# A graph layer with a routed feed-forward on one core: the opening, the turning of the weights, the clearing of the sums and the block loop rearranged

**Profile.** One profiled execution on the slowest core, in us unless ns is written; L12 is line 12 of the kernel. 1 busy time (PEld: TensorE's weight loads), 2 busy tenths in 40 slices (PEclk: granted clock), 3 DMA queues, 4 the chain that ended last, 5 costly groups with the idle time before them and its releaser, 6 DMA issues.

```text
span 2206.0 us, 39017 instructions
## 1 busy us (share of the span) xinstructions
PE 1657.4 (75%) x5334; PEld 974.9 (44%) x5334; DVE 1522.3 (69%) x3303; ACT 1178.9 (53%) x3433; POOL 1385.9 (63%) x1447
## 2 busy tenths in 40 slices
PE   4566666766666666666667899999999998888267
PEld 1233332333333333333333455555555546777167
DVE  6453565655666655655656899999999985777546
ACT  6464655656566656556566655555555543333034
POOL 3275777777777777777777577777777750000256
PEclk6588988889888888899888999999999998999589
DMA  6559655555555555555555566667666671015043
GB/s 190 177 154 223 174 148 157 149 151 156 147 153 149 156 153 155 152 153 154 154 154 159 160 204 199 204 205 195 203 197 205 206 161 45 29 37 94 34 135 86
DMA packets 294571, 337.39 MB, mean 153 GB/s; under 512 B 112856, under 2 KB 249196, under 8 KB 294155
## 3 DMA queue, kind: packets, MB, share of 16 engines
q0 software_dynamic: 66288, 176.71, 26.4%
q1 hardware_dynamic: 220322, 147.59, 25.1%
q10 hardware_dynamic: 7926, 12.72, 2.1%
HBM read 257.06 MB, written 84.04 MB: 155 GB/s over the span
## 4 chain that ended last, share of the span: by engine, by line
PE 32%; issue 23%; POOL 21%; DMA 10%; DVE 9%; ACT 1%; DVEq 1%; POOLq 1%; SPq 1%; ACTq 0%
PE ps L1239 16%; POOL X L490 11%; PE ps L1240 8%; POOL rows_by_src L499 8%; DMA X<-h_rows,X 3%; DMA rows_by_src<-X,slot_to 2%; DMA X<-to_table 2%; PE ps L1264 1%; PE ps L1322 1%; PE ps L1333 1%; POOL rows_by_expert L549 1%; PE ps L1341 1%; DVE X L1009 1%; DMA arena<-in_dst_dram 1%; DVE arena L960 1%
## 5 line engine op out<-in xcount | busy, mean ns | idle before, releaser
L1239 PE MATMUL ps<-X,PROH 128*128 128x512 f32 x1760 | 1018.6, 663 | 415.2 <-DVE PROH L931 414.0
L490 POOL DMA_INDIRECT X<-h_rows,X x880 | 847.1, 963 | 353.8 <-issue 214.5
L946 DVE TENSOR_TENSOR arena<-arena,ps 128x769 f32 x880 | 835.4, 949 | 27.1 <-PE ps L1240 25.6
L612 ACT ACTIVATE PROH<-dist,ones_m 128x128 f32<-128x128 f32 x880 | 353.4, 402 | 587.8 <-PE ps L1240 555.7
L931 DVE TENSOR_TENSOR PROH<-X 128x256 f32<-128x256 f32 x880 | 376.2, 428 | 396.9 <-DMA X<-h_rows,X 296.9
L1239 PEld LDWEIGHTS ps<-X,PROH 128*128 128x128 f32 x1760 | 344.7, 208 | 553.9 <-DVE PROH L931 507.5
L1240 PEld LDWEIGHTS ps<-PROH 128*128 128x128 f32 x1760 | 360.3, 205 | 478.5 <-issue 478.5
L1240 PE MATMUL ps<-PROH 128*128 128x257 f32 x1760 | 561.9, 403 | 0.0
L499 POOL DMA_INDIRECT rows_by_src<-X,slot_to x416 | 421.6, 1014 | 143.3 <-issue 119.8
L609 ACT ACTIVATE dist<-iota_f,key_blk 128x128 f32<-128x128 f32 x440 | 176.6, 401 | 14.4
L609 ACT ACTIVATE dist<-iota_f,X 128x128 f32<-128x128 f32 x440 | 170.7, 388 | 0.8 <-DMA X<-rows_by_src 0.8
(11 more groups left out here) (219 smaller groups left out, 972.8 us busy)
## 6 DMA issues: line engine op xcount, KB each, us to landing
X<-rows_by_src SPq DMA_DIRECT2D x440, 129.0 KB
X<-in_edge_attr_dram SPq DMA_DIRECT2D x440, 128.0 KB, 2.2
X<-h_rows,X POOLq DMA_INDIRECT x880, 3.1
rows_by_expert<-rows ACTq DMA_DIRECT2D x1, 7252.0 KB, 49.0
arena<-rows_by_expert SPq DMA_DIRECT2D x14, 518.0 KB, 4.0
X<-to_table SPq DMA_DIRECT2D x440, 3.0 KB
rows_by_src<-X,slot_to POOLq DMA_INDIRECT x416, 2.9
rows_by_src<-w_gnn SPq DMA_DIRECT2D x1, 3225.0 KB, 15.0
```

Source lines behind the costliest of these rows:

```text
L490: g.indirect_dma_start(out=Xv[:, u, at_:at_ + D], out_offset=None, in_=table_rows[:, :], in_offset=bass.IndirectOffsetOnAxis(ap=Xi[:, u, 2 ...
L612: a.activation(OHv[:, u % RING, :], dist[:, (u % 2) * P:(u % 2 + 1) * P], ACT.Relu, scale=-1.0, bias=ones_m[:, 0:1]).then_inc(oh_ready, 1)
L946: v.tensor_tensor(sums, sums, ps[u % RING][:, 0:SW], ALU.add).then_inc(summed, 1)
L1239: nc.tensor.matmul(acc[:, 0:512], OHv[:, u % RING, :], Xv[:, u, 0:2 * D], start=True, stop=True)
```

**Timings so far.**

| what | value |
|---|---|
| median of 3 runs | 2213.19 us (2211.0 to 2214.06) |
| profiled execution: own time, span | 2207.79 us, 2206.0 us |
| PE, DVE busy | 1657.4 us (75%), 1522.3 us (69%) |
| ACT, POOL busy | 1178.9 us (53%), 1385.9 us (63%) |
| chain that ended last: PE, issue, POOL, DMA, DVE | 32%, 23%, 21%, 10%, 9% |

**Reference program.**

```python
h = layernorm(x)
raw(i) = concat([h[i], edge, h[i] + edge, h[i] * edge])          # 1024 wide
agg = segment_sum(raw(dst) @ W_fwd.T + b_fwd, src) + segment_sum(raw(src) @ W_back.T + b_back, dst)
y = leaky_relu(agg / max(count, 1)) + h
x = x + layernorm(y) * gamma + beta
z = layernorm(x)
e = argmax(z @ router_w.T + router_b)                            # one of 32 experts for each node
x = x + relu(relu(z @ w1[e] + b1[e]) @ w2[e] + b2[e])
```

**Modification.**

- Opening: the loads of the keys change order, and the shifted keys are loaded ahead of `x`. The running counts' high and low bfloat16 parts lie in rows 0 to 24 and 32 to 56 of one tile, so that one matmul adds both: a block's ranks take two matmuls in place of three, and the first four blocks' ranks come ahead of the tile sums. Of the 25 row statistics, 7 come before the counts; the other 18, their aggregation, the scales and the tile tables stand between the rank maxima. `h` is stored in four parts.
- The weights are loaded after ScalarE's first group, and their six pieces are turned one by one between groups 4 to 9, through two PSUM banks.
- The second half of the sums is cleared block by block in groups 12 to 36, no longer five blocks at a time in groups 8 to 32.
- Block loop: the router's weights are turned in its fourth turn, no longer ahead of it; the copy of the second set of transposed sums (`ST[:, 1]`) goes from VectorE to ScalarE, and ScalarE's square root of `r_stat` goes to the end of the turn.

```diff
-            for i, k in ((FROM, src), (TO, dst)):
+            for i, k in ((TO, dst), (FROM, src)):
                 sp.dma_start(keys[0:RP, i * RC:(i + 1) * RC],
...
-        pre_hi = carve(RC, BF16)
-        pre_lo = carve(RC, BF16)
+        parts = carve(RC + 1, BF16)
...
@@ ScalarE
+                if (b + 1) % H_PART == 0:
+                    b0 = b + 1 - H_PART
+                    a.wait_ge(h_rows, b + 1)
+                    a.dma_start(h_dram[0:(NBLK - 1) * P, :].rearrange("(p b) d -> p (b d)", p=P)[:, b0 * D:(b + 1) * D],
+                                h_sb[:, b0 * D:(b + 1) * D]).then_inc(h_out, 16)
...
-            with a.Fori(0, W_GROUP) as k:
+            a.wait_ge(flag_ready, 1)
+            keyed(0)
+            a.wait_ge(h_out, 64)
+            wr = w_raw.rearrange("p (d o i) -> p d o i", d=2, o=2)
+            for i, w in ((TO, w_fwd), (FROM, w_back)):
+                a.dma_start(wr[:, i], w.rearrange("(o p) i -> p o i", p=P)).then_inc(w_in, 16)
+            with a.Fori(1, W_GROUP) as k:
                 keyed(k)
...
             for i in range(6):
                 a.wait_ge(wt_ready, i + 1)
-                a.activation(w_gnn[:, i * 2 * D:(i + 1) * 2 * D], banks[i % 4], ACT.Copy).then_inc(wt_read, 1)
+                a.activation(w_gnn[:, i * 2 * D:(i + 1) * 2 * D], banks[2 + i % 2], ACT.Copy).then_inc(wt_read, 1)
+                with a.Fori(W_GROUP + i, W_GROUP + i + 1) as k:
+                    keyed(k)
...
+                if has(i, 1):
+                    a.wait_ge(sT_ready[1], i + 1)
+                    a.activation(ST[:, 1], ps[1][:, 0:6 * P].rearrange("p (k n) -> p k n", k=6),
+                                 ACT.Copy).then_inc(st_copied[1], 1)
...
@@ VectorE
             for b in range(NBLK):
                 v.wait_ge(rank_ready, b + 1)
                 if b:
                     v.wait_ge(rank_read, b)
                 v.tensor_tensor(po, po, rank_ps[b % RPS], ALU.max).then_inc(rank_read, 1)
+                if b < 6:
+                    statistics(7 + 3 * b, 10 + 3 * b)
+                elif b == 6:
+                    aggregated()
+                elif b == 8:
+                    scales()
+                elif b == 14:
+                    tables()
...
-                    for i in range(NBLK // 5):
-                        v.memset(arena[:, FROM_AT + 5 * i * SW:FROM_AT + 5 * (i + 1) * SW], 0.0).then_inc(zeroed, 1)
-                        with v.Fori(FIRST_ZERO + 5 * i, FIRST_ZERO + 5 * (i + 1)) as k:
-                            sums_of(d, k, False)
+                    with v.Fori(FIRST_ZERO, FIRST_ZERO + NBLK) as k:
+                        v.tensor_copy(arena[:, bass.ds((k - FIRST_ZERO) * SW + FROM_AT, SW)],
+                                      zero_c.broadcast_to([P, SW])).then_inc(zeroed, 1)
+                        sums_of(d, k, False)
...
-                if has(i, 0):
-                    v.wait_ge(sT_ready[1], i + 2)
-                    v.tensor_copy(ST[:, 1], ps[1][:, 0:6 * P].rearrange("p (k n) -> p k n", k=6)).then_inc(st_copied[1], 1)
...
@@ TensorE
+            def ranks(b0, b1):
+                for b in range(b0, b1):
+                    if b >= RPS:
+                        pe.wait_ge(rank_read, b - RPS + 1)
+                    r_ps = rank_ps[b % RPS]
+                    pick = both_h[0:KR, b:b + 1].broadcast_to([KR, RP])
+                    nc.tensor.matmul(r_ps, lower_h[0:RP, 0:RP], member[0:RP, b * RC:(b + 1) * RC], start=True, stop=False)
+                    nc.tensor.matmul(r_ps, pick, parts[0:KR, 0:RC], start=False, stop=True).then_inc(rank_ready, 1)
+
+            ranks(0, RPS)
             pe.wait_ge(past_ready, 1)
...
             tiles(0, W_GROUP)
-            weights_turned()
-            tiles(W_GROUP, 2 * GROUPS)
+            pe.wait_ge(w_in, 32)
+            for i in range(6):
+                weights_turned(i)
+                tiles(W_GROUP + i, W_GROUP + i + 1)
+            tiles(W_GROUP + 6, 2 * GROUPS)
...
             for i in range(DEPTH):
+                if i == 3:
+                    router_turned()
+                if i == DEPTH - 1:
+                    pe.wait_ge(rwT_copied, 1)
                 turn(i)
```

More of the change, by code:

```diff
@@ L21 @@
 BIG = 131072.0
-FIRST_ZERO = 8
+FIRST_ZERO = 12
 W_GROUP = 4
@@ L42 @@
 NONE = -1048576.0
+LO = 32
+KR = LO + (N + P - 1) // P
+H_PART = 8
 FULL = E // P
@@ L54, in gnn_ffn @@
     assert RP * RC == E and FT % ES == 0 and 2 * W_LEN <= SW and NX // 2 <= NBLK
-    assert (TILES - FULL) % EMPTY == 0 and FIRST_ZERO + NBLK < GROUPS
+    assert (TILES - FULL) % EMPTY == 0 and W_GROUP + 6 < FIRST_ZERO and FIRST_ZERO + NBLK < GROUPS
     ctx = ExitStack()
@@ L154, in gnn_ffn @@
         half_b = carve(NBLK)
-        one_col = carve(2 * NBLK, BF16)
-        ident_h = carve(P, BF16)
+        one_col = carve(NBLK + KR, BF16)
+        both = carve(NBLK)
+        both_h = carve(NBLK + 1, BF16)
         ones_h = carve(P, BF16)
@@ L271, in gnn_ffn @@
         f_o_ps = [banks[5 + i][:, 0:D] for i in range(3)]
-        t_ps = banks[0][0:NBLK, 0:RC]
+        t_ps = banks[0][0:KR, 0:RC]
         tot_ps = [banks[2][:, 0:NBLK], banks[1][:, 0:NBLK]]
@@ L301, in _ @@
                          dst[last + 1:E].rearrange("(a c) -> a c", a=1)).then_inc(next_in, 16)
+            sp.dma_start(x_sb[:, 0:(NBLK - 1) * D],
+                         x[0:(NBLK - 1) * P, :].rearrange("(p b) d -> p (b d)", p=P)).then_inc(x_in, 16)
+            sp.dma_start(x_sb[0:TAIL, (NBLK - 1) * D:], x[(NBLK - 1) * P:N, :]).then_inc(x_in, 16)
             sp.wait_ge(const_ready, EMPTY_AT)
@@ L434, in _ @@
             g.memset(empty.rearrange("p (a w) -> p a w", w=SENT)[:, :, SENT - 1], NONE).then_inc(const_ready, 1)
-            g.memset(one_col[:, NBLK - 1:NBLK], 1.0).then_inc(const_ready, 1)
+            g.memset(one_col[:, NBLK - 1:NBLK + LO:LO], 1.0).then_inc(const_ready, 1)
             g.memset(ones_m[:, :], 1.0).then_inc(const_ready, 1)
@@ L485, in _ @@
             g.nop().then_inc(tables_done, 1)
-            g.wait_ge(h_out, 32)
+            g.wait_ge(h_out, 64)
             g.wait_ge(from_init, 16 * (NBLK + 1))
@@ L564, in _ @@
             a.nop().then_inc(st_copied[0], 1)
+            a.nop().then_inc(st_copied[1], 1)
             a.nop().then_inc(xT_copied, 1)
@@ L600, in _ @@
                 a.activation(arena[:, a0:a1], zero_c.broadcast_to([P, a1 - a0]), ACT.Copy).then_inc(evicted, 1)
[L601 to L605, removed]
             def one_hot(n, u, key):
@@ L642, in _ @@
                         ).then_inc(xs_init, 16)
-            with a.Fori(W_GROUP, GROUPS) as k:
+            with a.Fori(W_GROUP + 6, GROUPS) as k:
                 keyed(k)
@@ L660, in turn @@
                     a.activation(sm(2, 1), sm(12, 2)[:, 1:2], ACT.Sqrt, bias=eps_c).then_inc(x1_std, 1)
[L661 to L664, removed]
                 if has(i, 0):
@@ L679, in turn @@
                     a.activation(xn_c, arena[:, bass.ds(b * SW + XN_AT, D)], ACT.Copy).then_inc(xn_staged, 1)
+                if has(i, 2):
+                    b = i - 2
+                    a.wait_ge(r_stat, b + 1)
+                    a.activation(sm(0, 1), sm(13, 2)[:, 1:2], ACT.Sqrt, bias=eps_c).then_inc(r_std, 1)
             for i in range(DEPTH):
@@ L726, in _ @@
             v.nop().then_inc(summed, RING)
-            v.nop().then_inc(st_copied[1], 1)
             v.nop().then_inc(agg_read, 1)
@@ L784, in _ @@
             v.wait_ge(const_ready, CONSTS)
-            done(v.tensor_reduce(tot_col[0:NBLK, 0:1], t_ps, AX.X, ALU.add))
+            done(v.tensor_reduce(tot_col[0:NBLK, 0:1], t_ps[0:NBLK, :], AX.X, ALU.add))
             v.tensor_scalar(diag[0:NBLK, :], ident[0:NBLK, 0:NBLK], tot_col[0:NBLK, 0:1], None,
                             ALU.mult).then_inc(tot_asked, 1)
-            done(v.tensor_copy(ident_h, ident[:, :]))
+            done(v.tensor_tensor(both[0:KR, :], ident[0:KR, 0:NBLK], ident[0:KR, LO:LO + NBLK], ALU.add))
+            done(v.tensor_copy(both_h[0:KR, 0:NBLK], both[0:KR, :]))
             done(v.tensor_copy(ones_h, ones_m[:, :]))
             v.tensor_copy(lower_h, lower[:, :]).then_inc(prefix_ready, 1)
-            v.wait_ge(x_in, 32)
-            statistics(0, 5)
             v.wait_ge(tot_ready, 2)
@@ L797, in _ @@
             v.tensor_copy(last_row_i[:, :], sm(8, NBLK)[0:1, :]).then_inc(last_known, 1)
[L798 to L803, removed]
+            done(v.tensor_tensor(own[0:KR, 0:NBLK], tile_f[0:KR, FROM * NBLK:], both[0:KR, :], ALU.mult))
+            done(v.tensor_reduce(tot_col[0:KR, 1:2], own[0:KR, 0:NBLK], AX.X, ALU.add))
+            done(v.tensor_tensor_scan(prefix[0:KR, :], ones_m[0:KR, 0:1].broadcast_to([KR, RC]), t_ps,
+                                      tot_col[0:KR, 1:2], ALU.mult, ALU.add))
+            done(v.tensor_copy(parts[0:KR, 0:RC], prefix[0:KR, :]))
+            v.tensor_tensor(parts[LO:KR, 0:RC], prefix[LO:KR, :], parts[LO:KR, 0:RC],
                             ALU.subtract).then_inc(prefix_ready, 1)
@@ L810, in _ @@
```

(109 more changed lines are left out.)

5 lines of the change are left out of this document (removed).

**Effect.** Run time went down by 2.2%.

The changed kernel takes 2163.03 us (median of 4 runs, 2160.92 to 2165.22) against 2212.1 us of the kernel before beside it: a ratio of 0.978, 95% interval 0.9763 to 0.9797, or 49 us less. The forecast was 2178 us, with a range from 2166 to 2197.

The account below looks back on a forecast made before the run. TensorE, then VectorE were taken to bound the opening, GpSimd's indirect DMAs the tiles, VectorE, then TensorE the block loop. Opening 10, tiles 4, loop start 6 and block loop 15 sum to 35 us: 2178 us, range 2166 to 2197.

Parts of the forecast that it names:

- All four mechanisms: The forecast's four places: opening 10 us, tiles 4, start of the block loop 6, block loop 15; sum 35 us.
- The opening: Up to the last rank maximum: two matmuls a block, VectorE's work between the maxima, ending near 66 us; 10 us gained.
- The block loop: ScalarE takes over VectorE's copy; TensorE then limits, 8.0 us a turn for 8.75, over 20 turns: 15 us gained.
- the 8.0: Block loop: us a turn taken for the changed kernel, where TensorE limits at about 7.5 us of work.
- That VectorE limited: Block loop before the change: VectorE, nearly always at work, limits 20 turns; 0.95 of 8.75 us goes on the copy.
- ScalarE's early wait for the variance: Block loop: ScalarE no longer waits for the variance ahead of its other copies; no size of its own.
- The start of the block loop: TensorE's 5.81 us wait for the router rows before its first transpose leaves the start: 6 us gained.
- The tiles: First pass, paced by GpSimd's indirect DMAs: six short stops and 25 short clears hide better, 4 us gained together.
- the padding transfer: First pass: 7,252 KB, part of some 11 us lost to GpSimd's indirect DMAs; it stays.
- The way to the slower side: Tiles: each of six stops empties the pipeline, 11 us each, 55 more against 31 gained elsewhere: 2237 us; slower 0.05.

**Why the prediction fell short.**

The forecast was 35 us less, 2178 us with a range down to 2166; the kernel took 2163.03, 49 us less. The main cause of the gain is the block loop: with its part of the change alone the kernel became 24.9 us faster (21.6 to 28.2 by the interval of the ratio), with the opening's part alone 14.8 (11.7 to 17.6). All four mechanisms were at work. Two terms were too small by about the same amount: the opening, 10 us against 14.8 alone and 16.5 in the trace, and the block loop, 15 us against 21.9 in the trace (with the start of the loop 21 against 24.9 alone).

- **The opening: a step left out.** The prediction said 10 us, from VectorE's work up to the last rank maximum, which would end at about 66 us. That work was sized well: 27 us and some waits from 36.4 us on were forecast, and it took 29.3 from 34.9 on, to 64.2 us; the earlier start is most of the 2 us by which the last maximum beat the forecast. The maxima began 10.1 us earlier than before since 8.6 us of statistics, their aggregation and the scales no longer stood ahead of them, and the counts ended 2 us earlier. The step that failed is what follows: from the last maximum to the first gather the sum had nothing, but the store of the pair table took 6.5 us where it had taken 10.8. TensorE's part and VectorE's nearly add: with the third matmul back the last maximum came 3.1 us later, with the statistics back ahead of the maxima 7.4, of 12.3 together. The overlap was the larger one.
- **The block loop: a turn sized too long.** The prediction said that VectorE limits the turn of 8.75 us, that TensorE has about 7.5 us of work, and then took 8.0 a turn over 20 turns, 15 us. TensorE's work was 7.2 us, and nothing came between: it was busy 80.00 of 80 us, and the turn was 7.16. The kernel before already had turns of 6.68 us early in its loop, where there is no routing yet. The step that failed is the 8.0: half a microsecond of waits was put on top of a work time that itself was too long. The other two figures erred the other way. The long turns of the kernel before were 18, of 8.54 us on the mean, not 20 of 8.75; with these and 7.2 the sum would have been 31 us, above the 21.9 that the two profiles differ by in the loop. With 18 turns of 8.54 it is 24, less the late wait below.
- **That VectorE limited was right.** It was not "nearly always at work" by its busy time, 60.93 of 80 us in mid-loop, but what ended its idle time there was its own earlier steps or nothing that the profile shows, and no other engine. With the copy put back on VectorE the turn went to 8.3 us and the loop grew by 14.6 us. Its last turns there took 8.08 us; less the copy's 0.95 that leaves, by estimate, 7.1 us of VectorE, so after the change VectorE and TensorE are nearly even. The prediction also gave a part to ScalarE's early wait for the variance. That part exists only while VectorE has the copy: the two together made 21.9 us, the copy 14.6 of them, and with the copy on ScalarE the early wait cost nothing (ratio 0.9771 against 0.978).
- **A wait late in the loop took some 3 us of this back.** The loads of the experts' weights hold the queue of the next block's rows, and one gap between aggregations was 10.23 us where 7.22 is usual. The prediction did not have it.
- **The start of the block loop** was forecast at 6 us, for the wait for the router's rows; 7.4 were measured, since the transposes of the weights and their copy left with the wait (9.1 us became 1.7).
- **The tiles** were forecast at 4 us, and the size held, in part by luck: the stage took 1729.3 us on the mean of four profiles with the old order and 1725.3 on that of five with the new one. How it came about was only half foreseen. GpSimd's idle time of 7 us at the one long stop went, and so did 5 us after the five long clears. But the loss beside the padding transfer, which was to stay, grew: GpSimd's idle time in the 75 us from its issue, the stop and the usual 0.3 us between two transfers left out, was 9 to 11 us in the profiles with the old order and 13 to 18 with the new one, where the padding is issued some 100 us later. No run shows why. With the tile stage of before put back the ratio rose from 0.978 to 0.9806, 5.7 us with some 5 us of uncertainty, and a part of that lies in the block loop, which was 5 us longer in that run's profile.
- **The way to the slower side**, six stops that each empty the pipeline, did not happen: GpSimd was busy 22.99 and 22.49 of 30 us in the stretches with the stops, its undisturbed rate.

What shortened the store of the pair table is read from traces. In the kernel before, 2 MB of weights were issued 1.1 us ahead of it, and for 5 us from its issue only the weights' queue moved data; in the changed kernel the weights come after the first tiles, and the store had sent 1.19 MB in as long. The Trainium skill, "Trainium Kernel Development and Optimization", Key Constraints, states that transfers issued from different engines' queues run on the same 16 engines and interleave. The traces agree: after those 5 us both queues' packets went out side by side (143 of the store and 226 of the weights from 82.5 to 88.4 us), and with the weights issued 3.4 us behind the store the next small load took 5.5 us and the first gather came 3.9 us later. No run put the weights back ahead of the store and changed nothing else. Nor were the order of the key loads, the four-part store of `h` and the turning of the router's weights put back singly.

On the copy, the Trainium skill, "Perfetto Trace Analysis", section "Optimizing Scalar/DVE Operations", gives VectorE the larger fixed cost of the two on a PSUM operand, and says of a saturated VectorE that work may go to ScalarE. This trace agrees in the whole, 0.95 us on VectorE and 0.79 to 0.81 on ScalarE for the same 768 columns; how much of that is the fixed cost no run separates.

**What to carry to other kernels.**

When one engine's operation is moved off a loop, size the new turn by the next engine's work summed from its own rows, and test whether anything comes between; take the old turn as a mean over the loop and count the turns that it holds for. Here the three guesses (8.0 for 7.2 us, 8.75 for 8.54, 20 for 18 turns) erred in both directions, and the sum hid it. Where a serial stretch is shortened, follow the gain to the next stage's first instruction, not to the end of the last one touched: a store behind it gave another 4.3 us. Where it is shortened in two ways, by less work on one engine and by overlap with another, put each back by itself: here they cost 3.1 and 7.4 us. A long stop of one engine shows in the pacing engine's idle time. In one piece the turning of the weights held GpSimd for 7.1 us; in six pieces, each between two groups of tiles, it no longer showed.

**What the runs showed of the hardware.**

- Clearing 769 columns by a copy of a broadcast zero took VectorE 0.57 us at the median, 0.75 ns a column. The row of a memset of 3845 columns reads 3.26 us, but right ahead of each of the five stand 0.75 us in which VectorE waited for nothing that the profile shows; with them it is 4.0 us, 1.04 ns a column. So the 25 short clears, 15.6 us in all, were no dearer than the five long ones (16.3 us by their rows, 20 with the time ahead).
- A step of VectorE can take longer while GpSimd works. In the changed kernel with the tile stage of before put back, GpSimd's addition and the step of 0.48 us that was longer there:

```profile
1879.62 0.64 POOL L543 TENSOR_TENSOR arena<-arena,X 128x256 f32 x1 [7.10 <-DMA arena<-in_x_dram]
...
1879.74 0.80 DVE L1067 SCALAR_TENSOR_TENSOR arena<-X,small,arena 128x256 f32 x1 [0.35 <-DVE X L1064]
```

Between 1805 and 2000 us the ten profiles have 49 steps of VectorE that took over 0.1 us longer than the same step otherwise, and every one of them overlapped such an addition. Many others overlapped one and were not longer, so what decides is open. The kernel before has 8 of them, 3.7 us in sum, the changed kernel one.

- The loads of the experts' weights occupied SyncE's queue for 16 us of issue (1939.8 to 1956.2 us), and the next block's row load, issued after them, took another 5.49 us to issue. The queue's timeline in the changed kernel, and the step of VectorE that waited, through GpSimd's addition, for the rows behind it:

```profile
1945.31 6.71 SPq L390 DMA_DIRECT2D arena<-in_L_ffn_W_dram  x2
...
1956.75 5.49 SPq L404 DMA_DIRECT2D arena<-h_rows  x1
```

```profile
1965.68 0.48 DVE L1069 SCALAR_TENSOR_TENSOR arena<-X,small,arena 128x256 f32 x1 [3.36 <-POOL arena L543]
```
